# Four blocks on eight cores: three head buffers, the first head's key rows made by TensorE, and a third attention with padded value weights

**Profiler page.** The page is one execution under the profiler, slowest core; times in us unless marked ns, Lnnn a source line. Parts: engine busy times, 40 slices in busy tenths (PEclk is TensorE's granted clock), DMA queues, the critical chain, the costliest instruction groups (busy, mean ns, idle before and its releaser), DMA issues.

```text
span 650.7 us, 11614 instructions; the slowest of 8 cores (638.2 to 650.7 us)
## 1 busy us (share of the span) xinstructions
PE 591.3 (91%) x4667; PEld 218.4 (34%) x4667; DVE 403.7 (62%) x854; ACT 514.9 (79%) x600; POOL 32.4 (5%) x36
## 2 busy tenths in 40 slices
PE   2679899899999899999999999999999899879974
PEld 1332234232332222333322233333233344446453
DVE  5510236775547798846369884636989657378363
ACT  3659799899998699999999999999999753312423
POOL 4340000000100000001000000100000010000000
PEclk9979799999999799999999999999999999999998
DMA  7655135452221222222222222222222000000000
GB/s 220 204 139 137 59 104 161 122 130 66 82 73 44 85 79 83 67 65 84 66 80 75 83 72 65 81 67 82 68 89 72 2 1 1 1 2 1 1 4 10
DMA packets 25932, 47.59 MB, mean 73 GB/s; under 512 B 2864, under 2 KB 5168, under 8 KB 25744
## 3 DMA queue, kind: packets, MB, share of 16 engines
q1 hardware_dynamic: 25584, 46.51, 24.8%
q10 hardware_dynamic: 288, 0.26, 0.1%
HBM read 42.24 MB, written 4.52 MB: 72 GB/s over the span
## 4 chain that ended last, share of the span: by engine, by line
PE 31%; ACT 15%; issue 12%; DVE 9%; POOL 1%; POOLq 0%; DVEq 0%
PE banks L687 14%; ACT ring L1237 14%; PE banks L659 10%; DVE stats L1384 1%; DVE XF L1847 1%; PE banks L724 1%; PE banks L563 1%; PE banks L753 1%; POOL rstd L1362 1%; PE banks L1076 1%; DVE XT L1794 1%; DVE XNo L1420 0%; DVE mv L1387 0%; DVE latent_q L1519 0%; PE banks L1000 0%
## 5 line engine op out<-in xcount | busy, mean ns | idle before, releaser
L1237 ACT ACTIVATE ring<-banks 128x1024 f32<-128x1024 f32 x488 | 453.6, 1078 | 31.6 <-PE banks L659 30.2
L687 PE MATMUL banks<-ring,VAUG 128*32 128x512 f32 x1952 | 263.5, 612 | 0.0
L659 PE MATMUL banks<-head_q,head_k 32*128 32x512 f32 x1024 | 173.2, 500 | 20.9 <-DMA head_q<-q_parts 11.5
L659 PEld LDWEIGHTS banks<-head_q,head_k 32*128 32x128 f32 x1024 | 74.3, 184 | 189.5 <-ACT ring L1237 119.3
L687 PEld LDWEIGHTS banks<-ring,VAUG 128*32 128x32 f32 x1952 | 38.8, 109 | 60.8 <-issue 53.7
L1256 ACT ACTIVATE ring<-banks 128x640 f32<-128x640 f32 x32 | 20.8, 701 | 21.6 <-PE banks L880 21.6
L1362 POOL TENSOR_TENSOR rstd<-spread,minus_half 128x4 f32<-128x4 f32 (+1 forms) x13 | 12.9, 995 | 470.2 <-DVE spread L1396 470.2
L1665 DVE COPY acc_sb<-banks 128x512 f32<-128x512 f32 x24 | 16.6, 690 | 31.4 <-PE banks L687 31.4
L1522 DVE TENSOR_REDUCE group_max<-banks 128x1 f32<-128x512 f32 x36 | 24.9, 692 | 17.1 <-PE banks L753 16.3
L1674 DVE TENSOR_REDUCE added<-banks 128x108 f32<-128x432 f32 (+1 forms) x24 | 13.3, 553 | 24.5 <-PE banks L724 24.5
L1182 ACT ACTIVATE dev<-spread 128x4 f32<-128x4 f32 (+2 forms) x10 | 2.0, 203 | 28.0 <-DVE spread L1396 22.3
(11 more groups left out here) (299 smaller groups left out, 627.3 us busy)
## 6 DMA issues: line engine op xcount, KB each, us to landing
head_k<-k_parts SPq DMA_DIRECT2D x64, 256.0 KB
head_q<-q_parts SPq DMA_DIRECT2D x64, 256.0 KB
eT<-in_table SPq DMA_DIRECT2D x1, 1536.0 KB, 11.4
eT<-in_ew SPq DMA_DIRECT2D x4, 384.0 KB, 6.7
X<-in_x SPq DMA_DIRECT2D x4, 256.0 KB, 5.9
k_parts<-KP SPq DMA_DIRECT2D x4, 256.0 KB, 3.2
k_parts<-XN SPq DMA_DIRECT2D x4, 256.0 KB, 3.3
q_parts<-QP SPq DMA_DIRECT2D x4, 256.0 KB, 6.7
```

The source lines that it names most:

```text
L659: last = T_.matmul(banks[:, 2 * (m % 3) + y, :], SK[b][rows_of, P * s:P * (s + 1)].bitcast(F32R), SQ[b][rows_of, :].bitcast(F32R), start=T ...
L687: last = T_.matmul(banks[32 * j:32 * (j + 1), 6 + r % 2, part], VAUG[:, tile, h // RUN, first:first + 32], held[j // 2][:, BANK * (j % 2) ...
L1237: A.activation(ring[:, u % RING, 2 * BANK * x_:2 * BANK * (x_ + 1)].rearrange("p (a n) -> p a n", a=2), banks[:, 2 * (m % 3):2 * (m % 3) + ...
```

**Starting point.**

| what | value |
|---|---|
| time, median of 3 runs | 653.32 us (652.25 to 658.02) |
| time of the profiled execution | 652.51 us |
| its span, slowest core (core 1) | 650.7 us; the other cores 638.2 to 647.3 us |
| PE / ACT / DVE busy | 591.3 us (91%) / 514.9 us (79%) / 403.7 us (62%) |
| main loop: first to last exponential | 37.4 to about 513 us |
| ACT idle ahead of its 488 exponentials of the loop | 31.6 us in all |
| PE idle ahead of the score matmuls | 20.9 us, 11.5 of them for DMA `head_q` |
| granted clock by slices of 16.3 us, the first eight | 9 9 7 9 7 9 9 9 tenths |
| third block, from the first keep-warm behind its tokens to the projected output | about 607 to 631.5 us |

**Reference program.**

```python
# block 1: 16 heads of 8 columns over all 2048 tokens
q, k, v = split_heads(x @ Wq), split_heads(x @ Wk), split_heads(x @ Wv)
attn = softmax(q @ k.T * 128 ** -0.5) + bias          # bias from rel_table, by clip(j - i)
out = layernorm(attn @ v) * gamma + beta
# block 2: latent attention with 4 heads of 32, then 8 experts (2 chosen) and a shared one
...
# block 3: 16 heads of 8 columns, rotary, window of 64 keys back, in sequences of 256
q, k, v = split(x @ w_attn.T); q, k = rotary(q), rotary(k)
scores = where((i - j >= 0) & (i - j <= 64), q @ k.T / sqrt(8), -1e30)
y = softmax(scores) @ v
out = y @ w_proj.T
# block 4: layernorm, 8-bit weights dequantised, 128 -> 512 -> 128 with silu, half of it added
```

**Modification.**

- **Start.** Projections run in the order of `PARTS_ORDER` (k0, q0, k1 to k3, q1 to q3). Head 0's key rows are no longer read back from DRAM: TensorE chooses them from the parts in SBUF with a matrix made from the identity, and VectorE copies the bank into the buffer. The query loads of heads 0 and 1 are issued as soon as the first query parts are stored. Value groups 1 and 2 are projected behind the flag's matmuls; group 3 behind the first three score units (before: groups 2 and 3 behind two units).
- **Loop.** Three buffers for heads in the safe path, in the same memory: the load of head i waits until pass i-3 is scored. Loads hung on a head's load move with it.
- **Code.** What follows the loop on TensorE stands in the safe branch, behind its loop, and again in the other branch.
- **Third block.** Each head's 8 value columns stand in a 32-column stripe of zeros at an offset by its group of four heads, so the four groups add up in one bank of 128 columns, and so do the row sums with `stripes` of ones. One reciprocal and one product of 128 columns for each query tile, one matmul for the output. The keep-warm matmuls ahead of the scores are 7 instead of 14, those ahead of the last block 29 instead of 20, and the bias matmuls of the scores stand behind the norms.

```diff
-WEIGHT_LOADS = 16
+WEIGHT_LOADS = 15
...
-WINDOW_SUMS = (((4, 5), (4, 5), (6, 7), (6, 7)), ((0, 1), (0, 1), (2, 3), (2, 3)))
+WINDOW_SUMS = ((4, 5), (0, 1))
 WINDOW_PROBS = ((3, 3, 4, 4), (5, 5, 6, 6))
-WINDOW_OUT = 4
+WINDOW_OUT = 6
...
+PARTS_ORDER = ((0, 0), (1, 0), (0, 1), (0, 2), (0, 3), (1, 1), (1, 2), (1, 3))
...
-        places = [(0, 11), (1, 4), (1, 6)] + ([(1, n) for n in (7, 8, 10, 11)] if g == 0 else []) + ([] if g == 0 else [(1, n) for n in (8, 9, 10, 11)])
+        places = ([(0, 11), (1, 3), (1, 5)] + [(1, n) for n in (6, 7, 9, 10)] if g == 0 else [(0, 11), (1, 4), (1, 6)]) + ([] if g == 0 else [(1, n) for n in (8, 9, 10, 11)])
...
+        safe_k = [SK[0][:, 0:BANK], SK[1][:, 0:BANK], SK[0][:, BANK:HALF]]
+        safe_q = [SQ[0][:, :], SQ[1][:, :], SK[1][:, BANK:HALF]]
...
+        vwin = flat_ring[:, 4 * OWN:4 * OWN + T * H1 * 32].rearrange("p (t h r) -> p t h r", t=T, h=H1)
...
-            for q in range(NQ):
-                store_parts(0, q, s_scr)
-            store_parts(1, 0, s_scr)
+            for k, q in PARTS_ORDER[0:NQ + 1]:
+                store_parts(k, q, s_first if k else s_scr)
...
-            def load_heads(i):
+            def load_heads(i, queries=True, keys=True):

                 g, h = divmod(i, H0)
-                b = i % 2
+                b = i % 3
                 kh, qh = k_parts[h], q_parts[h]
-                sp.dma_start(SK[b][:, 0:BANK], bass.AP(kh.tensor, kh.offset, [[BANK, PARTS * 2 * D0], [0, 2], [1, BANK]])).then_inc(f_load[b], 16)
-                sp.dma_start(SQ[b][:, :], bass.AP(qh.tensor, qh.offset + BANK * g, [[0, PARTS * 2], [TOK, 2 * D0], [1, BANK]])).then_inc(f_load[b], 16)
+                if keys:
+                    sp.dma_start(safe_k[b], bass.AP(kh.tensor, kh.offset, [[BANK, PARTS * 2 * D0], [0, 2], [1, BANK]])).then_inc(f_load[b], 16)
+                if queries:
+                    sp.dma_start(safe_q[b], bass.AP(qh.tensor, qh.offset + BANK * g, [[0, PARTS * 2], [TOK, 2 * D0], [1, BANK]])).then_inc(f_load[b], 16)
...
-            sp.wait_ge(s_scr, 10 * 16)
-            for i in range(2):
-                load_heads(i)
+            sp.wait_ge(s_first, 2 * 16)
+            load_heads(0, keys=False)
+            load_heads(1, keys=False)
+            sp.wait_ge(s_scr, 8 * 16)
+            load_heads(1, queries=False)
             for q in range(1, NQ):
...
-                    sp.wait_ge(f_st, 2 * STEPS * (i - 1))
+                    if i >= buffers:
+                        sp.wait_ge(f_st, 2 * STEPS * (i + 1 - buffers))
                     load(i)
...
-            project("k", 0, 1)
+            project(0, 1)
             turn_x(2)
-            project("k", 1, 1)
+            project(0, 0)
             turn_x(3)
-            project("k", 2, 1)
-            project("k", 3, 1)
-
-            for q in range(NQ):
-                project("q", q, 0)
+            for q in range(1, NQ):
+                project(q, 1)
+
+            for q in range(1, NQ):
+                project(q, 0)
...
+            def first_head_rows():
+
+                pe.wait_ge(s_rows, 2)
+                pe.wait_ge(s_da, A_at["x"] + NQ)
+                pe.wait_ge(s_main, NQ + 1)
+                pe.wait_ge(s_dd, NQ + 1)
+                both = (main_part, low_part)
+                for n in range(2):
+                    for y in range(NQ):
+                        last = T_.matmul(banks[ROWS * y:ROWS * (y + 1), 2, :], first_rows[:, n, :],
+                                         both[n][0][0:D0, BANK * y:BANK * (y + 1)], start=(n == 0), stop=(n == 1))
+                last.then_inc(s_taken, 1)
+
             pe.wait_ge(s_i16, 1)
-            pe.wait_ge(s_sqp, NQ)
-            values_of(0)
+            pe.wait_ge(s_sqp, NQ + 1)
             norms_of("kn", 0)
-            pe.wait_ge(s_sqp, NQ + 1)
+            first_head_rows()
             pe.wait_ge(s_sqd, 1)
             pe.wait_ge(s_sqa, 2)
             norms_of("qn", 1)
-            values_of(1)
+            values_of(0)
             pe.wait_ge(s_umax, 1)

             bk = fill_d(D_at["flag"])
             for z in range(2):
                 last = T_.matmul(bk[0:1, P * z:P * (z + 1)], norm_tops[:, z:z + 1], ident[:, :], start=True, stop=True)
             last.then_inc(s_fd, 1)
+            values_of(1)
+            values_of(2)
...
-                b = i % 2
+                b = i % 3
                 if s == 0 and x_ == 0:
-                    pe.wait_ge(f_load[b], 32 * (i // 2 + 1))
+                    pe.wait_ge(f_load[b], 32 * (i // 3) + (32 if b else 16))
+                if m == 0:
+                    pe.wait_ge(s_made, 1)
...
-            own_columns = XT[:, 0:BANK].rearrange("e (c r) -> e r c", c=GC)[:, 0:GRP, :]
...
-                scores_until(1)
-                if first_values:
-                    values_of(2)
+                scores_until(2)
+                if scores_first:
                     values_of(3)
                 scores_until(3)
...
+                keep_warm(7, bank_a(A_at["xw"]))
...
+                def window_values(a):
+                    if a == 0:
+
+                        pe.wait_ge(w_v, 1)
+                    for g in range(4):
+                        pe.wait_ge(w_p, WINDOW_PROBS[a][g])
+                        same, before = wsame[a][:, BANK * g:BANK * (g + 1)], wbefore[:, BANK * g + 4 * WIN * a:BANK * g + 4 * WIN * (a + 1)]
+
+                        def weights(kind, tile, j):
+                            return stripes[:, g, :] if kind else vwin[:, tile, 4 * g + j, :]
+
+                        def same_tile(kind, bk, stop):
+                            for j in range(4):
+                                last = T_.matmul(banks[32 * j:32 * (j + 1), bk, 0:P], weights(kind, a + 1, j), same[:, P * j:P * (j + 1)], start=(g == 0), stop=stop)
+                            return last
+
+                        for kind, bk in enumerate(WINDOW_SUMS[a]):
+                            if g < 3:
+                                same_tile(kind, bk, False)
+                            for j in range(4):
+                                T_.matmul(banks[32 * j:32 * (j + 1), bk, 0:WIN], weights(kind, a, j), before[:, WIN * j:WIN * (j + 1)], start=False, stop=False)
+                            if g == 3:
+                                last = same_tile(kind, bk, True)
+                    last.then_inc(w_pv, 1)
+
+                def window_project(a):
+
+                    pe.wait_ge(s_wproj, 64)
+                    pe.wait_ge(w_y, a + 1)
+                    T_.matmul(banks[:, WINDOW_OUT, P * a:P * (a + 1)], yturned[a], wproj[:, :], start=True, stop=True).then_inc(w_proj, 1)
+
+                def last_stage():
+
+                    keep_warm(29, banks[:, 1, :])
...
+                pe.wait_ge(s_dd, D_at["z"])
+                pe.wait_ge(w_sq, 2)
+                T_.matmul(banks[0:32, 6, SEEN], heads16[:, 0:32], wsquares[:, 0, SEEN], start=True, stop=True)
+                T_.matmul(banks[0:32, 7, 0:OWN], heads16[:, 0:32], wsquares[:, 1, 0:OWN], start=True, stop=True).then_inc(w_norm, 1)
+                same_biases(0, 3)
+                pe.wait_ge(s_da, A_at["h"])
+                same_biases(3, 4)
+                pe.wait_ge(w_qd, 3)
+                pe.wait_ge(w_qa, 1)
+                same_scores(0)
+
+                pe.wait_ge(w_top, 1)
+                for z in range(2):
+                    last = T_.matmul(banks[0:1, 6, 32 * z:32 * (z + 1)], wtop[:, z:z + 1], ident[0:32, 0:32], start=True, stop=True)
+                last.then_inc(w_topt, 1)
+                before_scores(0)
+                pe.wait_ge(w_wide, 1)
+                before_scores(1)
+                for pair in range(2):
+                    pe.wait_ge(w_p, pair + 1)
+                    same_biases(2 * pair, 2 * pair + 2)
+                same_scores(1)
+                window_values(0)
+                window_values(1)
+                window_project(0)
+                keep_warm(4, banks[:, 7, :])
+                window_project(1)
...
+            safe = pe.value_load(narrow[0:1, 0:1], min_val=0, max_val=1)
+            with pe.If(safe):
+                main_loop(scores, lambda s, j: STEPS * j + s, True)
+                behind_loop()
+            with pe.Else():
                 values_of(3)
...
-            keep_warm(14, bank_a(A_at["xw"]))
-            free_banks(A_at["h"], D_at["z"])
...
-                    for kind, bk in enumerate(WINDOW_SUMS[a][g]):
-                        def weights(tile, j):
-                            h = 4 * g + j
-                            return ones[:, :] if kind else vwin[:, tile, D1 * h:D1 * h + 32]
-
-                        def sums(j, first, n):
-                            at = P * g + first
-                            return banks[32 * j:32 * (j + 1), bk, at:at + n]
-
-                        for j in range(4):
-                            T_.matmul(sums(j, 0, WIN), weights(a, j), before[:, WIN * j:WIN * (j + 1)], start=True, stop=False)
```

(109 more changed lines are left out.)

404 lines of the change are left out of this document (243 added, 161 removed).

**Outcome.** The edit saved 3.1% of the run time.

| | before | changed |
|---|---|---|
| time, median | 655.67 us (lowest 652.25) | 634.85 us (633.39 to 635.03) |
| ratio | | 0.9694, 95% interval 0.9635 to 0.9754 |
| profiled span, slowest core | 650.7 us (core 1) | 632.8 us (core 6) |
| spans of the eight cores | 638.2 to 650.7 us | 624.4 to 632.8 us |

The kernel is 3.1% faster. The ratio compares the fast executions alone; one of the four of the kernel before took 667.93 us in a slow state. On all eight cores the traces give these marks in us; the last column is what the slowest core gained in each stretch. All are worked out from the timelines.

The account below looks back on a forecast made before the run. The prediction took a wait or short chain to set the end of each of three stretches, the loop between them keeping its pace. From 653.3 us it took 7 (start), 5 (loop) and 5 (third block): 636 us, range 629 to 645.

Parts of the forecast that it names:

- the start: Before the first scores: most of TensorE's 8.63 us idle (4 to 5) and ScalarE's 2.47 us gap go, together 7 us.
- the loop: Last block's scales stop delaying VectorE; ScalarE's 2.98 us idle, some slow clock and small head waits go, together 5 us.
- the third block: Tail: fewer keep-warm matmuls (about 1 us), one smaller reciprocal (about 3.5), one output matmul (0.7), together 5 us.
- The feared slow clock through the tail: Tail: the shorter keep-warm run leaves TensorE at its slow clock; with head 2's late load, the time ends near 657 us.
- the clock behind that: Loop, behind ScalarE's 2.98 us idle: some of the slow clock goes, estimated at 1 to 2 us.
- small waits for heads: Loop: small waits for the heads' data go, about 1 us.
- its strongest way to a loss: Head 2's load arrives late behind six 256 KB query stores; with a slow clock in the tail, time ends near 657 us.

**Why the prediction was right in its total and wrong in two of its terms.**

The prediction was 636 us, by 7 us from the start, 5 us from the loop and 5 us from the third block; measured were 634.85 us. The outcome has two main causes of about equal size, and the prediction named only one of them: a shorter third block (6.5 us net on the slowest core) and faster, earlier query products of the second block (6.5 us). The start and the first part of the loop, forecast at 12 us, brought 5.1 us. The total was met by luck: the unseen gain made up for the missing one.

**Third block: right, a little undersized.** Forecast were 5 us: fewer keep-warm matmuls (identity matmuls that only keep TensorE busy), one 128-column reciprocal behind the last values instead of the rest of four 256-column ones, one output matmul instead of four. With the third block changed alone the kernel took 642.92 us where the old one took 651.0 (ratio 0.9888). On the slowest core the block went from 34.8 to 28.1 us. The first scores began 6.5 instead of 7.6 us behind the turned tokens (forecast about 1 us); the values followed 0.8 us sooner than before, which the prediction had not; and from the first values to the statistics of the output it took 8.3 instead of 13.1 us (forecast 4.2 us). The last block gained 1.1 us more: its first matmuls ran 1.99 us instead of 3.58 us. Before, TensorE had idled 2.05 us ahead of that block, and on six of eight cores, the slowest among them, the matmuls then ran 3.1 to 3.7 us at the lower clock; with 29 keep-warm matmuls instead of 20 they took 1.99 us on every core, and the clock stayed at 1.00. The feared slow clock through the tail, from the shorter run ahead of the scores, did not come.

From this come off 1.3 us ahead of the block. About 1 us of it is GpSimd's memset of the value stripes, which ran beside three VectorE products that are on the path: they took 1.63 us instead of 0.68 us, and 0.68 us again with the memset put behind them. The Trainium skill, SBUF — State Buffer, section "Who interferes with whom", says that GpSimd and VectorE's second port pair exclude each other. The trace agrees: the first product took 1.37 instead of 0.28 us and ended 0.07 us behind the end of the 1.38 us memset.

**Loop: its term came to 3.3 of 5 us, and the larger gain there was not in it.** It counted 5 us for the last block's weights arriving earlier, the clock behind that, and small waits for heads. On the slowest core this stretch, the second and third sum, gave 3.3 us, but on the average of the eight cores 0.3 us. With two buffers instead of three the third sum took 0 to 3.3 us more, by core, and the whole kernel 635.62 us, about 1 us more. VectorE still waited for the weights until 64.91 us on the slowest core (66.75 before), but the wait no longer held TensorE up.

The largest single gain in the loop, 3.7 to 6.6 us by core and 6.5 us on the slowest, came from the four query products of the second block. The diff has them read a contiguous copy (0.89 us each instead of 1.53) and stand a step earlier. With both undone the kernel took 639.50 us against 634.26 us. With the contiguous copy alone undone the stretch lost 2.1 us. The other part is a chain. The last product stood next to a score unit that VectorE takes. VectorE still split the product's result and took the unit late, and TensorE idled 2.0 us on all eight cores. Its granted clock then fell on six of the eight (to 0.56 in a 5 us stretch of one) and not on the other two. That is what divides the gain by core: 3.7 us where the clock had stayed, up to 6.6 us where it had fallen. The prediction has no term for this hunk. The Trainium skill, SBUF — State Buffer, section "Door 1: The DMA port swizzle", says that accesses pay when each goes to a new 16-byte line; here neighbouring columns stood 512 bytes apart, and 1.53 against 0.89 us agrees with it.

**Start: the mechanism right, its worth wrong.** Forecast were 7 us. TensorE's wait for head 0 went from 8.63 to 2.07 us, ScalarE's second gap of 2.47 us went, and the first exponential came at 33.4 us instead of 37.4. At the end of the 16th exponential the slowest core was about 6.6 us ahead of the old one. But at the start of the 17th, the first of the third head, about 0.5 us was left, and when the first three heads were summed 1.8 us (69.0 to 67.2 us). On four cores TensorE waited 5.2 to 7.0 us for the third head, and its clock fell to 0.50. So the failed step is that the prediction carried the gain of the start to the end and put the wait for the third head at nothing in its sum. It had named that wait as its strongest way to a loss, but gave the six query stores ahead of the load as the reason. What the runs show is the moment of issue: on the slowest core the sync engine issued the load 8.6 us behind its last store. Issued right behind the same stores, with the same bytes, the load made no core wait over 0.5 us for the third head, in the traced execution of 628.58 us, and by the end of the third sum the latest core was 10.6 us ahead of the old kernel's, near the 12 us forecast. The median was 631.98 us. And with head 0's key rows read from DRAM as before, the kernel took 634.84 us: the rows made on the chip bring the slowest core nothing yet.

What stays open is what the sync engine does in the 4 to 8 us between its last store and the first load behind the branch, why three of four executions with the early load took 3 to 6 us more than the traced one, and how the query products' gain would divide with the copy alone at the old steps.

**What to carry to other kernels.**

When a stage is moved forward, price the next thing that it needs: the gain lasts only as far as the next transfer whose issue did not move with it. Read every hunk of a diff against the rows of its own instructions, the small ones too: a product that takes 1.5 us on the limiting engine, next to a unit that a second engine must free, can cost more than its own length, once in the wait and once more in the clock. Put a memset on GpSimd where VectorE is idle, not where it is merely free of dependence. And when a total comes out as forecast, check its terms: here two of three were off, and a fourth made up for them.

**What the runs showed of the hardware that was not expected.**

- A matmul whose moving fp32 operand of 384 columns is read at a stride of 512 bytes took 1.53 us for its pair of records, a contiguous one 0.89 us, both at a granted clock of 1.00.
- Between its last store and its first load behind a register load and a taken branch, the sync engine stood still for 4 to 8 us in both traces of the changed kernel, though the flag that it waits for there had long been written. With a load put ahead of the branch, the next one still came 7.0 us behind it on core 6.
- The same idle time of TensorE of 2.0 us was followed by the slow clock on six of eight cores of the kernel before and on seven of eight with the query products put back, and not on the rest; 6.98 us were followed by it.
- Beside GpSimd's memset of 1.38 us, a VectorE product of 128x128 (fp32) took 1.37 us instead of 0.28 us, and ended 0.07 us behind the memset.
- Which cores get the third head late differs: TensorE waited over 2 us for it on cores 0, 2, 4 and 6 in one run of the changed kernel, and on cores 0, 1 and 2 in the other.
